# Nine turns of expert blocks written out instead of eight, and the last blocks in order of filling

## The chip, the cores and the metric

The kernel runs on one core of a Trainium2 chip. The metric is the device time of one execution in microseconds (us), and lower is better. Everything about time below comes from one profiled execution of the kernel before and from its three timed runs.

## The reference

The reference is one transformer layer: layernorm, linear attention with residual, layernorm, then a mixture of 16 experts of which each token takes two, with residual. In float32, for 16 batches of 256 tokens with 128 features:

```
x = x + attention(layernorm(x))
probs = softmax(layernorm(x) @ router_w)          # 16 experts
w, idx = top_k(probs, 2)                          # 4096 tokens * 2 choices = 8192 rows
for each expert e: hidden = silu(xe @ gate_w[e]) * (xe @ up_w[e]);  out = hidden @ down_w[e]
x = x + sum over a token's two choices of w * out # choices past an expert's capacity get w = 0
```

## The kernel before, in words

**Stages.** The attention goes through the 16 batches one after another. For each batch the tokens are normalised, routed, and written by GpSimd (POOL) into a table in HBM, `xbuf` (in the trace `expert_rows`), one region of rows for each expert: 64 indirect DMAs of 128 rows each (L414). Then come the blocks: a block is 128 consecutive rows of one expert. A turn is eight blocks (`U = 8`), worked in four pairs.

**One pair of blocks.** SyncE (SP) loads the rows (`load_turn`, tile `xe`). TensorE (PE) transposes them (L1198), ScalarE (ACT) copies them (`xeT`), PE multiplies with gate and up weights (L1215), ACT takes silu (`sg`), VectorE (DVE) multiplies (`hidden`, L887, tile `hT`), PE multiplies with the down weights (L1227), ACT copies the result to `ye`, and POOL scatters the 128 result rows of each block to `y2` (in the trace `expert_results`) with one indirect DMA (L428, `scatter_turn`). DVE also copies the eight experts' weights for the turn (`weights`, L862, tile `ew`) and makes the scatter's row numbers (`targets`, L880, tile `dst`). The engines work in software pipeline: at step m of `in_turns`, pair m is transposed, pair m-1 goes through gate, up and `hidden`, pair m-2 through down.

**Rings.** `ye` and `dst` have 16 slots (`YR`), `xe` and `ew` eight (`XR`, `WR`). `slot_of` gives the slot: `(8 * i + u) % ring` in a turn that is written out, but plain `u`, 0 to 7, in a turn of the loop. Before DVE writes `dst` and before ACT writes `ye`, they wait until the scatter that last used the slot has landed (semaphores `d_ye`, one for each slot). The count to wait for is made by `landed`.

**Static and looped turns.** The 8192 rows make 64 full blocks if every expert's share divides by 128; shares don't, so there are more blocks, and their number is known only at run time. `STATIC = 8` turns are written out, and the rest runs in a loop with the turn number in a register (`Fori`), on every engine. The loop tests at its end, so its body runs at least once. The number of turns is worked out on DVE (`blocks`, `turns_i`) and is at least `MINTURNS = 9`. For the inputs of this case, counted from the reference, there are 71 blocks: 16 first blocks, 39 more full ones and 16 last blocks, one for each expert, that are partly filled. They fit into nine turns of 72 places, the last place empty. An empty place reads spare rows whose target is past the end of `y2`, so that the scatter writes nothing.

**Order of the blocks.** First blocks, full blocks level by level, then the last blocks by expert number. `active` marks which blocks exist, `cum` counts them (a scan on DVE, L828), and from them come tables of row numbers (`row_i`) and experts (`eblk`).

**Reading back.** A batch's output is x plus two weighted rows for each token. `read_back(turn)` on SP waits until the scatters of that turn and the one ahead of it have landed, and reads the batches listed in `SOON` (`yg`). DVE adds them (`add_batch`, four instructions at L279 for a batch), and ACT or SP writes them out. If one of those batches had rows in a later block (`limit`, `over`), all would be read again. The other batches are read at the end, each when the number of landed blocks (`b_landed`, which PE counts up after it has done all its turns) has reached that batch's last block (`last_i`). Batch 15 goes last, through a loop of its own (L377, L935, L593).

The lines that the change and the steps touch:

```
    SOON = {1: (0, 1), 3: (2, 3, 4), 5: (5, 6, 7)}
...
            for i in range(FIRSTS, STATIC):
...
                load_turn(i, table_of(sp, row_i, later(i), SPARE))
...
            store(1)
            read_back(5)
            with sp.Fori(STATIC, turns_of(sp)) as i:
                load_turn(i, table_of(sp, row_i, later(i), SPARE))
            store(3)
```

Of the kernel before, what the change touches and what calls it, by code (L numbers as in the profile page):

```python
# [6 lines left out]
BLK = 128  # L7
# [9 lines left out]
def linear_attention_moe(nc, x, w_qkv, w_out, b_out, router_w, gate_w, up_w, down_w,  # L17
# [17 lines left out]
    I32, U32 = mybir.dt.int32, mybir.dt.uint32  # L35
# [26 lines left out]
    STATIC = K * NTOK // BLK // U  # L62
    MINTURNS = STATIC + 1
# [3 lines left out]
    NL = LEV * E  # L67
    XR, YR, WR = 8, 16, 8
    HALF = NT // 2

    SOON = {1: (0, 1), 3: (2, 3, 4), 5: (5, 6, 7)}
# [5 lines left out]
    with ExitStack() as ctx:  # L77
# [38 lines left out]
        step_f = sb("step_f", [P, LEV])  # L116
        rowc_i = sb("rowc_i", [P, NL], I32)
        rowc = sb("rowc", [P, NL + E])
# [46 lines left out]
        active = sb("active", [P, NL + E])  # L165
        ones_l = sb("ones_l", [P, NL + E])
        cum = sb("cum", [P, NL + E])
        rowv = sb("rowv", [P, NL + E])
        match = sb("match", [P, NL + E])
# [121 lines left out]
        def _(sp):  # L291
# [70 lines left out]
            store(1)  # L362
            read_back(5)
            with sp.Fori(STATIC, turns_of(sp)) as i:
# [74 lines left out]
        def _(act):  # L439
# [141 lines left out]
            for g in SOON[5]:  # L581
# [17 lines left out]
        def _(dve):  # L599
# [166 lines left out]
            nc.vector.tensor_scalar(step_f[:, :], step_i[:, :], float(BLK - 1), None, ALU.add).then_inc(c_dve, 1)  # L766
            nc.vector.tensor_copy(rowc[:, 0:NL], rowc_i[:, :]).then_inc(c_dve, 1)
# [6 lines left out]
            dve.wait_ge(c_dve, 14 + len(SOON))  # L774
# [46 lines left out]
            nc.vector.tensor_tensor(active[:, NL:], cnt, whole[:, :], ALU.is_gt).then_inc(T["left"], 1)  # L821
            nc.vector.tensor_tensor(rowc[:, NL:], whole[:, :], rowc[:, 0:E], ALU.add).then_inc(T["starts"], 1)
            dve.wait_ge(d_ew, 48)

            def places():
                dve.wait_ge(T["left"], 1)
# [5 lines left out]
                nc.vector.tensor_scalar(blocks[:, :], cum[:, NL + E - 1:], float((MINTURNS - FIRSTS) * U), None, ALU.max).then_inc(T["blocks"], 1)  # L832
# [56 lines left out]
            def blocks_of_batches():  # L889
# [6 lines left out]
                                        step_f[0:NB, :].unsqueeze(2).to_broadcast([NB, LEV, E]), ALU.is_gt)  # L896
                nc.vector.tensor_tensor(ahead[:, NL:], c, whole[0:NB, :], ALU.is_gt).then_inc(T["in_batch"], 1)

            def last_blocks():
# [3 lines left out]
                dve.wait_ge(T["last_in"], 1)  # L903
# [389 lines left out]
```

## Time and profile before

| | |
|---|---|
| median of three runs | 222.68 us (220.94 to 223.64) |
| the profiled execution | 222.13 us |
| its span, first to last instruction | 220.2 us |
| POOL busy | 139.1 us, 63% |
| DVE busy | 155.1 us, 70% |
| PE busy | 153.6 us, 70% |

The span leaves 1.93 us of the profiled execution's own time outside the first and last instruction. Times in the rows are us from the start of the span. A busy share is an average over the attention and the expert part, which have different limits.

### The profile page before, as it was taken

Reading aid. Unit: us, or ns where it says so; the run is one execution under the profiler, and the core shown is the slowest. Engines: PE = TensorE matmul, PEld = TensorE weight load, DVE = VectorE, ACT = ScalarE, POOL = GpSimd, SP = SyncE. Lnnn points to the kernel's source line nnn. Section 1 sums busy time; section 2 is a strip of 40 time slices with the busy share of each in tenths; the row PEclk is TensorE's granted clock in tenths of the full one; section 3 lists DMA queues with packets and bytes.
Section 4 is the critical chain, followed back from the end, with each engine's and each line's share of the span. In section 5 each row is a group of like instructions: output and inputs, shape, how many; then the busy total and the mean of one; then the engine's idle time right before and its main releaser. Section 6 shows DMA issues by size and latency. Waiting matters only on the chain.

```text
span 220.2 us, 4297 instructions
## 1 busy us (share of the span) xinstructions
PE 153.6 (70%) x949; PEld 129.3 (59%) x949; DVE 155.1 (70%) x752; ACT 98.9 (45%) x317; POOL 139.1 (63%) x154
## 2 busy tenths in 40 slices
PE   8686688879867898664599979966586961980000
PEld 8464567758745667443499969856476850770000
DVE  5688777876698766897576678976775781466643
ACT  4647535465665545634646446543343520240000
POOL 4001676556577775777777787777777777777700
PEclk9969555555599655996569999999998898596555
DMA  3799811011111114311233655557366417517663
GB/s 73 208 299 291 253 39 48 26 42 43 51 38 59 51 50 103 95 48 48 70 91 98 166 137 146 146 172 191 100 179 207 122 48 236 165 32 206 192 189 108
DMA packets 33144, 26.79 MB, mean 122 GB/s; under 512 B 4668, under 2 KB 29505, under 8 KB 33120
## 3 DMA queue, kind: packets, MB, share of 16 engines
q1 hardware_dynamic: 24944, 16.35, 27.8%
q0 software_dynamic: 4352, 8.47, 11.6%
q10 hardware_dynamic: 3824, 1.71, 2.8%
q8 instruction: 8, 0.13, 0.3%
q14 instruction: 16, 0.13, 0.2%
HBM read 14.57 MB, written 12.47 MB: 123 GB/s over the span
## 4 chain that ended last, share of the span: by engine, by line
PE 37%; DVE 13%; POOL 12%; ACT 11%; DMA 11%; issue 9%; SPq 3%; DVEq 1%; POOLq 1%; ACTq 1%; PEldq 0%
POOL expert_results L428 12%; PE bank L1215 10%; PE bank L1101 7%; PE bank L1116 6%; PE bank L1227 4%; DMA expert_results<-ye,dst 4%; ACT xn L464 4%; DMA xs<-in_L_attn_x_dram 3%; PE bank L1086 3%; PE bank L1198 3%; DVE ksb L630 3%; DVE xa L653 2%; PE bank L1092 1%; DVE st L605 1%; DMA wqkv_sb<-in_L_attn_W_qkv_dram 1%
## 5 line engine op out<-in xcount | busy, mean ns | idle before, releaser
L414 POOL DMA_INDIRECT expert_rows<-xf,slots x64 | 63.5, 992 | 46.7 <-ACT xf L498 23.0
L428 POOL DMA_INDIRECT expert_results<-ye,dst x72 | 73.0, 1014 | 22.5 <-issue 19.2
L1215 PE MATMUL bank<-xeT,ew 128*128 128x128 f32 x224 | 33.1, 294 | 3.0 <-issue 2.2
L1215 PEld LDWEIGHTS bank<-xeT,ew 128*128 128x128 f32 x224 | 29.6, 206 | 5.7 <-issue 4.8
L560 ACT ACTIVATE sg<-bank 128x256 f32<-128x256 f32 x36 | 13.8, 383 | 26.6 <-PE bank L1215 26.6
L1101 PE MATMUL bank<-ksb,xn 128*128 128x128 f32 x64 | 15.4, 380 | 13.3 <-DVE ksb L630 13.3
L887 DVE TENSOR_TENSOR hT<-sg,bank 128x256 f32<-128x256 f32 x36 | 14.9, 413 | 13.5 <-ACT sg L560 13.1
L880 DVE TENSOR_SCALAR dst<-xe,eblk 128x1 uint32<-128x1 f32 x56 | 13.7, 264 | 13.2 <-DMA expert_results<-ye,dst 8.5
L1198 PE MATMUL bank<-ident,xe 128*128 128x128 f32 x72 | 16.0, 312 | 9.5 <-DMA xe<-expert_rows 9.1
L1101 PEld LDWEIGHTS bank<-ksb,xn 128*128 128x128 f32 x64 | 11.6, 256 | 18.2 <-DVE ksb L630 17.4
L1227 PE MATMUL bank<-ew,hT 128*128 128x128 f32 x112 | 18.4, 288 | 5.2 <-DVE hT L887 5.2
L1116 PE MATMUL bank<-ms,qsb 128*128 128x145 f32 x64 | 18.2, 428 | 4.7 <-ACT ms L457 4.2
L862 DVE COPY ew<-ew_sb 128x384 f32 x56 | 19.2, 383 | 2.1 <-PE bank L1227 1.1
L555 ACT ACTIVATE xeT<-bank 128x256 f32<-128x256 f32 x36 | 13.6, 380 | 12.9 <-PE bank L1198 12.6
L571 ACT ACTIVATE ye<-bank 128x256 f32<-128x256 f32 x36 | 13.8, 384 | 12.0 <-PE bank L1227 8.9
L1227 PEld LDWEIGHTS bank<-ew,hT 128*128 128x128 f32 x112 | 15.2, 196 | 6.4 <-DVE hT L887 5.2
L1116 PEld LDWEIGHTS bank<-ms,qsb 128*128 128x128 f32 x64 | 13.4, 278 | 6.6 <-ACT ms L457 6.2
L1198 PEld LDWEIGHTS bank<-ident,xe 128*128 128x128 f32 x72 | 10.0, 160 | 11.0 <-issue 5.8
L464 ACT ACTIVATE xn<-xs,nb,rs 128x127 f32<-128x127 f32 x32 | 13.9, 481 | 1.8 <-DVE nb L615 1.5
L457 ACT ACTIVATE gsb<-bank 128x128 f32<-128x128 f32 x16 | 4.4, 277 | 22.4 <-PE bank L1101 22.4
L1086 PE MATMUL bank<-wall,xnT 128*128 128x144 f32 x64 | 14.4, 363 | 0.0
L498 ACT ACTIVATE xf<-xa,nb,rs 128x128 f32<-128x128 f32 x32 | 13.9, 484 | 0.5 <-DVE nb L671 0.3
(172 smaller groups left out, 304.8 us busy)
## 6 DMA issues: line engine op xcount, KB each, us to landing
xe<-expert_rows SPq DMA_DIRECT2D x72, 65.0 KB, 2.1
yg<-expert_results SPq DMA_DIRECT2D x16, 256.0 KB, 2.8
xs<-in_L_attn_x_dram SPq DMA_DIRECT2D x2, 768.0 KB, 8.0
out_dram<-yg ACTq DMA_DIRECT2D x11, 128.0 KB, 2.0
expert_results<-ye,dst POOLq DMA_INDIRECT x72, 2.6
expert_rows<-tailrows SPq DMA_DIRECT2D x17, 65.0 KB, 5.5
expert_rows<-xf,slots POOLq DMA_INDIRECT x64, 2.3
out_dram<-yg SPq DMA_DIRECT2D x5, 128.0 KB, 2.0
```

Source lines behind the costliest of these rows:

```text
L414: nc.gpsimd.indirect_dma_start(out=xbuf, out_offset=bass.IndirectOffsetOnAxis(ap=slots[:, col:col + 1], axis=0), in_=xf[:, t, :], in_offse ...
L428: nc.gpsimd.indirect_dma_start(out=y2, out_offset=bass.IndirectOffsetOnAxis(ap=dst[:, v:v + 1], axis=0), in_=ye[:, v, :], in_offset=None, ...
L464: ins = nc.scalar.activation(xn[:, q % XNR, j, 1:], xs[:, t, 1:D], ACT.Identity, bias=nb1[:, t:t + 1], scale=rs1[:, t:t + 1])
L498: ins = nc.scalar.activation(xf[:, t, 0:D], xa[:, t, 0:D], ACT.Identity, bias=nb2[:, q % R, j:j + 1], scale=rs2[:, t:t + 1])
L862: ins = nc.vector.tensor_copy(ew[:, v, :], ew_sb[:, bass.ds(experts[u], 1), :].rearrange("p o h -> p (o h)"))
L887: nc.vector.tensor_tensor(hT[:, p % 2, :], sg[:, p % 2, :], banks[2 + p % 2][:, 2 * P:4 * P], ALU.mult).then_inc(B["hT"], 1)
L1086: ins = mm(banks[1][:, j * KC:(j + 1) * KC], xnT[:, q % R, j * P:(j + 1) * P], wall[:, D:], start=True, stop=True)
L1101: ins = mm(banks[2][:, 0:D], xn[:, q % XNR, j, :], ksb[:, q % R, j, :], start=(j == 0), stop=(j == TB - 1))
L1116: ins = mm(banks[5][:, j * (DE + 1):(j + 1) * (DE + 1)], qsb[:, q % R, j * P:(j + 1) * P], ms[:, q % R, :], start=True, stop=True)
L1198: ins = nc.tensor.transpose(banks[p % 2][:, u * P:(u + 1) * P], xe[:, v, 0:D], ident[:, :])
L1215: ins = mm(banks[2 + p % 2][:, (2 * c + u) * P:(2 * c + u + 1) * P], weights_of(i, 2 * p + u)[:, c * D:(c + 1) * D], xeT[:, p % 2, u * P:( ...
L1227: ins = mm(banks[4 + p % 2][:, u * D:(u + 1) * D], hT[:, p % 2, u * P:(u + 1) * P], weights_of(i, 2 * p + u)[:, 2 * D:], start=True, stop= ...
```

## The change

The change writes nine turns out in place of eight (`STATIC`), with the loop left behind them. `MINTURNS` keeps its value, nine. With 71 blocks the number of turns is nine, so the loop's one body has turn number 9, the tenth turn, and all its eight places are empty. Since a turn of the loop uses slots 0 to 7, and the ninth written turn (number 8) also uses 64 % 16 = 0 and on, `landed` now rounds up: the tenth turn waits in slots 0 to 7 for the scatters of turn 8. Batches 8, 9 and 10 join the ones read back between the blocks, behind turn 6, and `read_back(5)` now stands behind the loads of turn 8. Batch 5 is added inside turn 8. The last blocks are put in four groups by how full they are, fullest first; for that `active`, `cum` and the other tables have 576 columns in place of 528, and a few small DVE instructions come in. Counted from the reference's inputs, the last blocks of batches 12, 13, 14 and 15 are numbers 71, 71, 71 and 71 before, and 60, 66, 67 and 71 after; those of batches 8, 9 and 10 are 48, 50 and 53 both times.

```diff
-    STATIC = K * NTOK // BLK // U
-    MINTURNS = STATIC + 1
+    STATIC = K * NTOK // BLK // U + 1
+    MINTURNS = STATIC
...
-    SOON = {1: (0, 1), 3: (2, 3, 4), 5: (5, 6, 7)}
+    SOON = {1: (0, 1), 3: (2, 3, 4), 5: (5, 6, 7), 6: (8, 9, 10)}
...
-            return eng.snap(16 * i + 16 * (STATIC * U // ring - STATIC + more))
+            return eng.snap(16 * i + 16 * (-(-STATIC * U // ring) - STATIC + more))
...
-            store(1)
+                if i == 7:
+                    store(1)
             read_back(5)
+            read_back(6)
             with sp.Fori(STATIC, turns_of(sp)) as i:
...
-            for g in SOON[5]:
+            for g in SOON[5] + SOON[6]:
...
-            nc.vector.tensor_tensor(active[:, NL:], cnt, whole[:, :], ALU.is_gt).then_inc(T["left"], 1)
-            nc.vector.tensor_tensor(rowc[:, NL:], whole[:, :], rowc[:, 0:E], ALU.add).then_inc(T["starts"], 1)
+            nc.vector.tensor_tensor(left[:, :], cnt, whole[:, :], ALU.subtract).then_inc(T["left"], 1)
+            nc.vector.tensor_tensor(rowc[:, NL:].rearrange("p (b e) -> p b e", b=LEFTS), whole[:, :].unsqueeze(1).to_broadcast([P, LEFTS, E]),
+                                    rowc[:, 0:E].unsqueeze(1).to_broadcast([P, LEFTS, E]), ALU.add).then_inc(T["starts"], 1)
+            dve.wait_ge(T["left"], 1)
+            nc.vector.tensor_scalar(left_i[:, :], left[:, :], -(BLK + 0.5 + BLK / LEFTS / 2), -LEFTS / BLK, ALU.add, ALU.mult).then_inc(T["left"], 1)
...
+                if now[1] == (8, 3):
+                    add_batch(5)
...
-            for g in range(SOON[5][0], NB - 1):
+            for g in range(SOON[5][1], NB - 1):
                 add_batch(g)
...
-                pe.wait_ge(d_ye[v], 16 * (last_static * U // YR))
+                pe.wait_ge(d_ye[v], 16 * ((last_static * U + YR - 1 - v) // YR))
```

On POOL, before, the last rows of the program are these (DMA is the indirect scatter of one block, `x64` a run of 64 of them):

```order
L414 DMA expert_rows<-xf,slots 131200x130 x64
L428 DMA expert_results<-ye,dst 8704x128 x64
L250 TENSOR_LOAD turns_i
...
L428 DMA expert_results<-ye,dst 8704x128 x2
L426 REGISTER_ALU
L428 DMA expert_results<-ye,dst 8704x128 x2
L426 REGISTER_ALU
L428 DMA expert_results<-ye,dst 8704x128 x2
L426 REGISTER_ALU
L428 DMA expert_results<-ye,dst 8704x128 x2
L436 ISA
L436 COMPARE_AND_BRANCH
```

And with the change:

```order
L421 DMA expert_rows<-xf,slots 131200x130 x64
L435 DMA expert_results<-ye,dst 8704x128 x72
L255 TENSOR_LOAD turns_i
...
L435 DMA expert_results<-ye,dst 8704x128 x2
L433 REGISTER_ALU
L435 DMA expert_results<-ye,dst 8704x128 x2
L433 REGISTER_ALU
L435 DMA expert_results<-ye,dst 8704x128 x2
L433 REGISTER_ALU
L435 DMA expert_results<-ye,dst 8704x128 x2
L443 ISA
L443 COMPARE_AND_BRANCH
```

The body of the loop holds the same eight scatters; 72 stand ahead of it in place of 64.

On DVE, before, this is the end of the loop's body and what follows it (d_ye7 is the landing of slot 7's last scatter, d_yg5 that of batch 5's read):

```order
L880 ISA [waits d_xe6,d_ye6]
L880 TENSOR_SCALAR dst<-xe,eblk 128x1
L880 ISA [waits d_xe7,d_ye7]
L880 TENSOR_SCALAR dst<-xe,eblk 128x1
L885 REGISTER_ALU
L887 TENSOR_TENSOR hT<-sg,bank 128x256 [waits b_sg]
L885 REGISTER_ALU
L887 TENSOR_TENSOR hT<-sg,bank 128x256 [waits b_sg]
L274 ISA
L274 COMPARE_AND_BRANCH
L279 SCALAR_TENSOR_TENSOR yg<-yg,wts,xa 128x128 [waits d_yg5]
```

With the change:

```order
L896 ISA [waits d_xe6,d_ye6]
L896 TENSOR_SCALAR dst<-xe,eblk 128x1
L896 ISA [waits d_xe7,d_ye7]
L896 TENSOR_SCALAR dst<-xe,eblk 128x1
L901 REGISTER_ALU
L903 TENSOR_TENSOR hT<-sg,bank 128x256 [waits b_sg]
L901 REGISTER_ALU
L903 TENSOR_TENSOR hT<-sg,bank 128x256 [waits b_sg]
L279 ISA
L279 COMPARE_AND_BRANCH
L284 SCALAR_TENSOR_TENSOR yg<-yg,wts,xa 128x128 [waits d_yg6]
```

The adds of nine batches, 6 to 14, stand behind the loop (before, ten: 5 to 14); the waits in the body are now on the scatters of turn 8 (before, on those of turn 6).

On SP the loads of turn 8 stood inside the loop, behind `read_back(5)`. With the change these are the rows between turn 8's last load and the loop's first:

```order
L321 DMA xe<-expert_rows 128x130
L337 TENSOR_LOAD soon_i [waits d_ye8,d_ye7,d_ye9,d_ye6,d_ye10,d_ye5,d_ye11,d_ye4,d_ye12,d_ye3,d_ye13,d_ye2,d_ye14,d_ye1,d_ye15,d_ye0,t_soon]
...
L341 DMA yg<-expert_results 128x2x256
L337 TENSOR_LOAD soon_i [waits d_ye0,d_ye15,d_ye1,d_ye14,d_ye2,d_ye13,d_ye3,d_ye12,d_ye4,d_ye11,d_ye5,d_ye10,d_ye6,d_ye9,d_ye7,d_ye8,t_soon]
...
L341 DMA yg<-expert_results 128x2x256
L255 TENSOR_LOAD turns_i [waits t_tables]
L371 UNCONDITIONAL_BRANCH
```

Both groups of three reads (`yg`) moved ahead of the loop's loads and behind those of turn 8.

## Rows read from the trace of the kernel before

**Rows 1.** The costliest groups: busy us, mean ns of one, idle before, releaser.

```profile
L428 POOL DMA_INDIRECT expert_results<-ye,dst x72 | 73.0, 1014 | 22.5 <-issue 19.2
```

**Rows 2.** Timeline of POOL: start us, duration us, line, operation, idle before it.

```profile
114.50 1.24 POOL L428 DMA_INDIRECT expert_results<-ye,dst  x1 [0.86 <-ACT ye L571]
116.05 0.97 POOL L428 DMA_INDIRECT expert_results<-ye,dst  x1 [0.30 <-issue]
...
199.13 1.01 POOL L428 DMA_INDIRECT expert_results<-ye,dst  x1 [0.30 <-ACT ye L571]
...
205.58 0.97 POOL L428 DMA_INDIRECT expert_results<-ye,dst  x1 [0.30 <-issue]
...
208.13 0.97 POOL L428 DMA_INDIRECT expert_results<-ye,dst  x1 [0.30 <-issue]
```

**Rows 3.** Timeline of SP's DMA issues in the last 45 us.

```profile
180.59 1.54 SPq L336 DMA_DIRECT2D yg<-expert_results  x3
183.92 4.59 SPq L316 DMA_DIRECT2D xe<-expert_rows  x8
```

**Rows 4.** Timeline of ACT from 176 us.

```profile
193.78 0.38 ACT L571 ACTIVATE ye<-bank 128x256 f32<-128x256 f32 x1
...
218.07 0.41 ACTq L593 DMA_DIRECT2D out_dram<-yg  x1
```

**Rows 5.** The chain that ended last, from 206 us: start, us, what.

```profile
208.13 2.07 DMA expert_results<-ye,dst
...
211.29 0.38 SPq L371
...
213.24 2.66 DMA yg<-expert_results
...
215.91 0.02 SPq L379
```

**Rows 6.** The same chain at 163 us, where DVE waits for a landing.

```profile
163.73 4.00 DMA expert_results<-ye,dst
...
168.02 0.42 DVE hT L887
168.44 0.04 issue
168.48 0.81 PE bank L1227 x4
169.29 0.43 PE bank L1198 x2
169.72 1.71 PE bank L1215 x8
```

**Rows 7.** Timeline of DVE at the end.

```profile
197.37 0.61 DVE L279 SCALAR_TENSOR_TENSOR yg<-yg,wts,xa 128x128 f32<-128x128 f32 x2
...
199.47 0.61 DVE L279 SCALAR_TENSOR_TENSOR yg<-yg,wts,xa 128x128 f32<-128x128 f32 x2
...
211.90 0.61 DVE L279 SCALAR_TENSOR_TENSOR yg<-yg,wts,xa 128x128 f32<-128x128 f32 x2 [3.89 <-DMA yg<-expert_results]
...
214.77 0.61 DVE L279 SCALAR_TENSOR_TENSOR yg<-yg,wts 128x128 f32<-128x128 f32 x2
216.35 0.64 DVE L935 SCALAR_TENSOR_TENSOR yg<-yg,wts,xa  x2 [0.97 <-SPq L379]
```

**Rows 8.** Timeline of PE and SP from 197 us: last matmuls, reads behind them.

```profile
197.75 0.68 PE L1227 MATMUL bank<-ew,hT 128*128 128x128 f32 x4 [0.93 <-DVE hT L887]
198.88 12.79 SPq L371 DMA_DIRECT2D yg<-expert_results  x7
209.32 2.35 SPq L371 DMA_DIRECT2D yg<-expert_results  x3
```

**Rows 9.** Stretches: busy us and count of each engine, granted clock, DMA share, GB/s.

```profile
187.00:191.00 4.00, 3.32 (x13) 2.61 (x14) 1.69 (x6) 0.77 (x2) 3.09 (x4) 0.50 0.63 171
195.00:199.00 4.00, 2.51 (x19) 2.00 (x17) 2.66 (x10) 1.80 (x5) 2.93 (x3) 1.00 0.15 46
203.00:209.00 6.00, 0.00 (x0) 0.00 (x0) 3.35 (x12) 0.00 (x0) 4.75 (x5) 0.50 0.67 205
```

**Rows 10.** Groups of DVE instructions in the tables, and of weight copies.

```profile
L862 DVE COPY ew<-ew_sb 128x384 f32 x56 | 19.2, 383 | 2.1 <-PE bank L1227 1.1 <-issue 0.8
...
L828 DVE TENSOR_TENSOR_SCAN cum<-ones_l,active 128x528 f32<-128x528 f32 x1 | 1.3, 1251 | 0.0
...
L821 DVE TENSOR_TENSOR active<-bank,whole 128x16 f32<-128x16 f32 x1 | 0.2, 165 | 0.0
```

More of the change, by code:

```diff
@@ L164, in linear_attention_moe @@
         whole = sb("whole", [P, E])
[L165 to L169, printed above, removed]
+        left = sb("left", [P, E])
+        left_i = sb("left_i", [P, E], I32)
+        active = sb("active", [P, NL + LCOLS])
+        ones_l = sb("ones_l", [P, NL + LCOLS])
+        cum = sb("cum", [P, NL + LCOLS])
+        rowv = sb("rowv", [P, NL + LCOLS])
+        match = sb("match", [P, NL + LCOLS])
         rowp = sb("rowp", [P, 1])
@@ L820, in _ @@
             dve.wait_ge(T["whole"], 1)
[L821 to L822 removed]
+            nc.vector.tensor_tensor(left[:, :], cnt, whole[:, :], ALU.subtract).then_inc(T["left"], 1)
[3 more added lines that the diff above has]
+            nc.vector.tensor_scalar(left_i[:, :], left[:, :], -(BLK + 0.5 + BLK / LEFTS / 2), -LEFTS / BLK, ALU.add, ALU.mult).then_inc(T["left"], 1)
+            dve.wait_ge(T["left"], 2)
+            nc.vector.tensor_tensor(active[:, NL:].rearrange("p (b e) -> p b e", b=LEFTS),
+                                    iota_e[:, 1:LEFTS + 1].unsqueeze(2).to_broadcast([P, LEFTS, E]),
+                                    left_i[:, :].unsqueeze(1).to_broadcast([P, LEFTS, E]), ALU.is_equal).then_inc(T["left"], 1)
             dve.wait_ge(d_ew, 48)
             def places():
[L826 removed]
+                dve.wait_ge(T["left"], 3)
                 dve.wait_ge(T["active"], 1)
@@ L831, in places @@
                 dve.wait_ge(T["cum"], 1)
-                nc.vector.tensor_scalar(blocks[:, :], cum[:, NL + E - 1:], float((MINTURNS - FIRSTS) * U), None, ALU.max).then_inc(T["blocks"], 1)
+                nc.vector.tensor_scalar(blocks[:, :], cum[:, NL + LCOLS - 1:], float((MINTURNS - FIRSTS) * U), None, ALU.max).then_inc(T["blocks"], 1)
             def rows_of_places():
@@ L895, in blocks_of_batches @@
                 nc.vector.tensor_tensor(ahead[:, 0:NL].rearrange("p (b e) -> p b e", b=LEV), c.unsqueeze(1).to_broadcast([NB, LEV, E]),
-                                        step_f[0:NB, :].unsqueeze(2).to_broadcast([NB, LEV, E]), ALU.is_gt)
-                nc.vector.tensor_tensor(ahead[:, NL:], c, whole[0:NB, :], ALU.is_gt).then_inc(T["in_batch"], 1)
+                                        step_b[0:NB, :].unsqueeze(2).to_broadcast([NB, LEV, E]), ALU.is_gt)
+                nc.vector.tensor_tensor(ahead[:, NL:].rearrange("p (b e) -> p b e", b=LEFTS), c.unsqueeze(1).to_broadcast([NB, LEFTS, E]),
+                                        whole[0:NB, :].unsqueeze(1).to_broadcast([NB, LEFTS, E]), ALU.is_gt).then_inc(T["in_batch"], 1)
             def last_blocks():
@@ L903, in last_blocks @@
                 dve.wait_ge(T["last_in"], 1)
+                nc.vector.tensor_tensor(ahead[:, NL:], ahead[:, NL:], active[0:NB, NL:], ALU.mult).then_inc(T["last_in"], 1)
+                dve.wait_ge(T["last_in"], 2)
                 nc.vector.tensor_reduce(last[0:NB, :], ahead[:, :], AX, ALU.max).then_inc(T["last"], 1)
```

10 lines of the change are left out of this document (7 added, 3 removed).

## The prediction

> **What bounds the kernel now.** I read first the costliest groups, then POOL's timeline, then the chain at the end. POOL spends 73.0 us on 72 scatters [rows 1]. Its timeline shows the first of them at 114.50 us and the last at 208.13, and each one between starts 0.30 us behind the one before it, whatever releaser is named [rows 2]. So from 114.5 us on POOL sets the pace: 1.28 us for a block (0.97 and 0.30), 94.6 us in all, and the other engines follow it. The chain by line shows much PE and DVE there, but it follows only the releaser that was nearest; the 0.30 us gaps, the same with and without a wait, say that POOL was never short of work. For instance the first result of turn 8 is ready at 193.78 [rows 4], five us before POOL comes to it at 199.13 [rows 2].
>
> Behind the last scatter stands a tail of 11.1 us: landing at 210.2, three reads that SP issues 0.98 us apart ((2.35 - 0.38) / 2), the read of batch 15 at 213.24, its landing, two pairs of sums, the write at 218.07 and 2.15 us to the end at 220.2 [rows 4, 5, 7, 8]. So only two things are worth time here: the number of scatters, and what stands between the last useful landing and the end.
>
> **The change part by part.**
>
> Loads of turn 8 ahead of the read back: before, they are issued at 183.92, behind the reads at 180.59 [rows 3], and PE stands idle for them. Since POOL comes to turn 8 only at 199.13, this idle time is worth nothing, and moving the loads gives nothing. What each queue is moved past: SP passes three reads (1.54 us) and then three more, and the wait for turn 6's landings, at about 190 us (its last scatter starts nine places before 199.13, at 187.6, and lands some 2 us later). The tenth turn's loads come after that, at about 193 to 198 us, ten us before they are needed.
>
> Tables in DVE: two small instructions more (0.165 us each by the nearest row), two that grow from 16 to 64 columns, one more product in `last_blocks`, and 528 columns become 576 in some seven instructions; the scan takes 1.251 us, so 9% of it is 0.11 us, and all together some 1 us [rows 10]. None stands ahead of POOL's first wait: POOL is busy with the rows of the attention until 113.64 us (114.50 less its idle 0.86) [rows 2], and DVE's part of pair 0 is a product that waits for ACT. I take 0, between 0 and 0.5 us.
>
> Fullest first: batches 12, 13 and 14 have their last block at 60, 66 and 67 in place of 71. Before, their reads stand in a row from 209.32 to 211.29 and batch 15's at 213.24 [rows 5, 8]. If everything else stayed, the last read could go at about 209.4, and 3.8 us would fall away.
>
> The empty tenth turn: POOL gets eight more scatters. An empty one costs the same: place 72 before is such a one, the row at 208.13 with 0.97 us, and it lands after 2.07 us [rows 2, 5]. 8 by 1.28 is 10.2 us, from 209.4 to 219.6, and landing at about 220.5. That alone is no later than the end is now.
>
> But DVE, PE and ACT go through the body in order too. DVE can't make the target of the tenth turn's place 7 before the scatter of turn 8's place 7 has landed, at 210.2 (208.13 and 2.07) [rows 5]. Queued behind that wait on DVE are the sums of nine batches, 6 to 14; on PE, the counting of landed blocks, for which SP's reads of batches 11 to 15 wait; on ACT, the writes of batches 5 to 14. Before, the same waits were for turn 6's scatters, and DVE's adds behind the loop began at 197.37 [rows 7].
>
> DVE's way through: from a landing to the end of the next `hT` takes 0.71 us (163.73 + 4.00 = 167.73, to 168.44) [rows 6]. That gives 210.9 for pair 2. Pair 3's `hT` needs gate and up of pair 3, which stand on PE behind down of pair 1, which needs pair 1's `hT`. Pair 1's comes with the landing of place 5: 205.58 + 2.07 + 0.71 = 208.4 [rows 2, 5, 6]. Then down 0.81, gate and up 1.71 [rows 6], silu 0.4 and `hT` 0.42 with gaps of some 0.2: 211.9. This uses durations at the slow clock, since PE does next to nothing around it: where PE is idle, as at 203 to 209, the granted clock is 0.50, that is 1.2 GHz, and it is still 0.50 at 187 to 191, just after an idle stretch; in the busy stretch at 195 to 199 it is 1.00 [rows 9]. At the fast clock, with half the 2.5 us of matmuls on this way, it would be 210.9 + 0.42 = 211.3, since pair 2's `hT` is then the later one.
>
> The sums: two batches take 199.47 - 197.37 = 2.10 us without a wait [rows 7], so nine take 9.45, from 211.9 to 221.35. Are their rows there? Batches 6 to 10 are read by 196 us. PE's last matmuls start at about 211.95. Before, the first read behind them went 1.13 us after their start (197.75 to 198.88) [rows 8]; now PE passes some more counts, so 1.6 us: 213.6. Then 14.6, 15.6, 16.5 at 0.98 us each for batches 12, 13, 14, and batch 15 1.95 us later (211.29 to 213.24), at 218.5, landing 2.66 us later at 221.1 [rows 5, 8]. All are there when DVE comes to them, batch 15 included. So DVE is the bound of the tail, by a small margin.
>
> From the end of batch 14 to the end of the span: before 214.77 + 0.61 = 215.38 to 220.2, 4.8 us [rows 7]. Of that 0.5 us may have been a wait for the read (215.91) [rows 5]; so 4.3 to 4.8. I take 4.8, as DVE has also a register to load there.
>
> Sum: 221.35 + 4.8 = 226.2 us of span, 6.0 more than 220.2. With 1.93 us around it 228.1, against 222.13 in the profiled execution. That one lies 0.55 us under the median, so against the median of 222.68 it is 228.7; I say 228.5, 2.6% slower. Two per cent, 4.5 us, is about what a measurement of this kernel can tell from no change.
>
> What the pages add. Weight copies of DVE lie beside POOL: each 383 ns [rows 10]. Before, eight lie at 183 to 195 us, and POOL's scatters there keep 0.97 to 1.00 us, four of them in four us at 187 to 191, 3.09 us in all [rows 9]. The Trainium skill, SBUF — State Buffer, "SBUF: two separate sides", says that a float32 copy of VectorE holds the port pair that GpSimd needs for descriptors, and the other one fully blocks. By that rule the eight copies more, which now lie beside turn 8's scatters, would put its end off by up to 8 by 0.383 = 3.1 us. The row shows nothing of it here, so it is a rival and not a term.
>
> **The rivals.**
>
> *Only POOL's tail counts.* If DVE and PE get through the tenth turn early (the wait falls on turn 7's scatters, or the four pairs come in time to hide), the sums are done before 219, and the end is POOL's: 219.6, landing 220.5, PE's last waits, about 221 of span; 222.9, or 223.4 on the median. Against it: the program's ring and count name turn 8's slots.
>
> *Faster.* The body of the loop isn't entered, or costs nothing, and what is left is the 3.8 us between the reads: span 216.4, 218.9 on the median. Against it: the test stands at the body's end, and so it must run.
>
> *Turn 8's scatters end later.* POOL's eight scatters lengthen beside the eight copies by up to 3.1 us, from 0.97 to 1.35 us each, or the last one lands after 4.00 us as the one at 163.73 did [rows 6] in place of 2.07. That makes up to 3.1 us more, 231.6. For the first speaks nothing in the rows; against the second, that no batch is read there any more.
>
> *In between.* The tail's 4.3 in place of 4.8, the fast clock (0.6) and landings that overlap sums better: 226 to 227.
>
> **How the numbers follow.** The forecast has 0.66 with its own range from 226.5 to 230.5 (DVE free at 211.3 to 212.5, nine batches at 1.05 to 1.2 us, tail 4.3 to 4.8); in between 0.08; POOL's tail 0.13; later turn 8 0.08; faster 0.05. From 223.0 to 231.5 leaves out the faster case and a little above, and takes in all else. The bound of slower by over 2% is 227.1: the forecast but for a tenth of it, and the later case, give 0.67; same is 0.28; faster 0.05.
>
> **What would show it.** In the changed profile: 80 scatters, 0.30 us apart, the 72nd still starting at about 208, the last at about 218.4. DVE's target instructions wait on `expert_results` landings between 200 and 210, and its first add behind the loop starts at about 212 and nine batches follow without a gap. SP's first read behind the blocks goes at about 213.6, not 198.9. PE's clock is 0.50 in that stretch. I'd be wrong if adds stand before 210 us behind the loop, or POOL's pace in the blocks isn't 1.28 us, or the end follows POOL's last landing at once.

## The result, and the profile after

| | before | after |
|---|---|---|
| median of 10 timed runs | 222.83 us (220.94 to 224.77) | 232.67 us (227.72 to 235.12) |
| profiled execution | 222.13 us | 233.38 us |
| its span | 220.2 us | 231.6 us |
| first scatter of results starts | 114.50 | 113.98 |
| last scatter of results starts | 208.13 | 221.84 |
| POOL's closing DRAIN ends | 217.03 | 231.39 |
| ACT's closing DRAIN ends | 220.00 | 228.24 |

The change makes the kernel slower. Of the twelve executions of after (the ten in the table and two more) ten lie between 232.0 and 235.2 us. The ratio of the comparison, 1.027 with the interval 1.019 to 1.036, rests on the two others (227.72 and 229.24 us), in which the mean granted TensorE clock was 0.84 and 0.88 in place of 0.76 to 0.80. A repetition on another chip gave 1.061 (1.056 to 1.067). The medians lie 4.4% apart here and 4.9% there. The forecast, 228.5, fits the first ratio (1.027 by 222.68 is 228.8), but that is luck: at clocks near those two (0.84 and 0.86) the kernel before took 218.23 and 217.91 us on the chips of the experiments, again some 10 us less. Against the median of after the forecast is 4 us short, and that median lies above its whole range, 223.0 to 231.5. So the sign was right and somewhat more than half of the size (5.8 of 9.8 us between the medians), and some 4 us are missing. What follows finds them.

The first row to read is the costliest group. It has eight scatters more than [rows 1], but the mean also rose, from 1014 to 1060 ns.

```profile
L435 POOL DMA_INDIRECT expert_results<-ye,dst x80 | 84.8, 1060 | 24.8 <-issue 22.2
```

The timeline of POOL in after says where that comes from. These rows answer to [rows 2]; the columns are the same.

```profile
113.98 1.44 POOL L435 DMA_INDIRECT expert_results<-ye,dst  x1 [0.76 <-ACT ye L578]
...
207.80 0.97 POOL L435 DMA_INDIRECT expert_results<-ye,dst  x1 [0.30 <-ACT ye L578]
...
212.91 1.07 POOL L435 DMA_INDIRECT expert_results<-ye,dst  x1 [0.30 <-issue]
214.28 4.68 POOL L435 DMA_INDIRECT expert_results<-ye,dst  x1 [0.30 <-issue]
219.27 0.97 POOL L435 DMA_INDIRECT expert_results<-ye,dst  x1 [0.30 <-issue]
...
221.84 0.98 POOL L435 DMA_INDIRECT expert_results<-ye,dst  x1 [0.30 <-issue]
```

The 72nd scatter, the last one that writes anything, starts at 207.80, as before. Eight empty ones follow at the same pace, and one of them, at 214.28, takes 4.68 us, 3.7 more than the others.

The timeline of DVE in after (it answers to [rows 7]) shows the tenth turn's waits, the end of the loop and the sums behind it.

```profile
201.67 0.27 DVE L896 TENSOR_SCALAR dst<-xe,eblk 128x1 uint32<-128x1 f32 x1 [6.49 <-DMA expert_results<-ye,dst]
...
210.12 0.27 DVE L896 TENSOR_SCALAR dst<-xe,eblk 128x1 uint32<-128x1 f32 x1 [0.75 <-DMA expert_results<-ye,dst]
...
211.40 0.42 DVE L903 TENSOR_TENSOR hT<-sg,bank 128x256 f32<-128x256 f32 x1 [0.64 <-ACT sg L567]
211.74 0.61 DVE L284 SCALAR_TENSOR_TENSOR yg<-yg,wts,xa 128x128 f32<-128x128 f32 x2
...
217.51 0.61 DVE L284 SCALAR_TENSOR_TENSOR yg<-yg,wts 128x128 f32<-128x128 f32 x2
219.55 0.61 DVE L284 SCALAR_TENSOR_TENSOR yg<-yg,wts,xa 128x128 f32<-128x128 f32 x2 [1.43 <-DMA yg<-expert_results]
```

The sums run from 211.74 to 218.12 without a gap, and the long scatter ends at 218.96, 0.84 us after them. Behind the blocks SP reads (it answers to [rows 3, 8]) and ACT writes (to [rows 4]):

```profile
190.51 1.52 SPq L341 DMA_DIRECT2D yg<-expert_results  x3
193.83 4.58 SPq L321 DMA_DIRECT2D xe<-expert_rows  x8
...
213.86 5.01 SPq L378 DMA_DIRECT2D yg<-expert_results  x4
220.92 0.40 SPq L384 DMA_DIRECT2D yg<-expert_results  x1
```

```profile
213.09 4.40 ACTq L590 DMA_DIRECT2D out_dram<-yg  x6
218.15 5.88 ACTq L593 DMA_DIRECT2D out_dram<-yg  x4
226.28 0.41 ACTq L600 DMA_DIRECT2D out_dram<-yg  x1
```

After its last instruction each engine has a DRAIN, and the program ends when all have finished. Their rows in after (count, duration in ns as min/median/max, first and last start in us):

```profile
L79 POOLq DRAIN  x1: 16482/16482/16482, 214.9 to 214.9; - x1
...
L79 ACTq DRAIN  x1: 8/8/8, 228.2 to 228.2; - x1
```

The same rows of before, which the prediction had not read:

```profile
L77 POOLq DRAIN  x1: 16858/16858/16858, 200.2 to 200.2; - x1
...
L77 ACTq DRAIN  x1: 8/8/8, 220.0 to 220.0; - x1
```

```profile
218.49 3.96 DMA yg<-expert_results
```

From the end of the last scatter to the end of the DRAIN it is 7.93 us before (209.10 to 217.03) and 8.57 in after (222.82 to 231.39).

With that the 11.4 us of span add up: first scatter 0.5 earlier; eight scatters at 1.28, 10.2; the long one, 3.7; what is left over between the first scatter and the last, 0.3; DRAIN 0.6 longer; less the 3.0 us by which it was hidden: -0.5 + 10.2 + 3.7 + 0.3 + 0.6 - 3.0 = 11.3.

### The profile page after: what moved, and what is told of

It is laid out like the page before. It is cut to its first block, busy times and chain, and to the rows that moved or that the text cites. A ratio compares the mean times of both kernels' runs of the same rounds, so it can differ in the third digit from the quotient of the medians.

```text
span 231.6 us, 4522 instructions
## 1 busy us (share of the span) xinstructions
PE 160.8 (69%) x1005; PEld 135.2 (58%) x1005; DVE 162.2 (70%) x777; ACT 103.1 (45%) x329; POOL 150.9 (65%) x162
## 4 chain that ended last, share of the span: by engine, by line
PE 31%; DVE 17%; POOL 12%; issue 11%; ACT 10%; DMA 8%; SPq 4%; DVEq 1%; ACTq 1%; PEldq 0%; POOLq 0%; PEld 0%
POOL expert_results L435 12%; PE bank L1236 8%; PE bank L1122 6%; PE bank L1137 6%; ACT xn L471 4%; DMA xs<-in_L_attn_x_dram 3%; PE bank L1248 3%; DVE ksb L637 3%; DVE xa L660 3%; PE bank L1219 2%; DMA yg<-expert_results 2%; PE bank L1107 2%; DVE st L612 1%; PE bank L1113 1%; DMA xe<-expert_rows 1%
## 5 line engine op out<-in xcount | busy, mean ns | idle before, releaser
L435 POOL DMA_INDIRECT expert_results<-ye,dst x80 | 84.8, 1060 | 24.8 <-issue 22.2
L1236 PE MATMUL bank<-xeT,ew 128*128 128x128 f32 x256 | 38.5, 298 | 5.8 <-ACT xeT L562 2.6
L1236 PEld LDWEIGHTS bank<-xeT,ew 128*128 128x128 f32 x256 | 34.5, 209 | 9.0 <-issue 5.5
L567 ACT ACTIVATE sg<-bank 128x256 f32<-128x256 f32 x40 | 15.3, 383 | 32.4 <-PE bank L1236 32.4
L896 DVE TENSOR_SCALAR dst<-xe,eblk 128x1 uint32<-128x1 f32 x64 | 15.6, 264 | 19.8 <-DMA expert_results<-ye,dst 19.4
L1248 PE MATMUL bank<-ew,hT 128*128 128x128 f32 x128 | 21.7, 294 | 6.2 <-DVE hT L903 6.0
L903 DVE TENSOR_TENSOR hT<-sg,bank 128x256 f32<-128x256 f32 x40 | 16.5, 413 | 12.9 <-ACT sg L567 12.4
L1219 PE MATMUL bank<-ident,xe 128*128 128x128 f32 x80 | 17.8, 312 | 10.3 <-DMA xe<-expert_rows 9.6
L878 DVE COPY ew<-ew_sb 128x384 f32 x64 | 22.4, 390 | 2.7 <-issue 2.2
L1248 PEld LDWEIGHTS bank<-ew,hT 128*128 128x128 f32 x128 | 17.8, 202 | 8.3 <-DVE hT L903 6.6
L562 ACT ACTIVATE xeT<-bank 128x256 f32<-128x256 f32 x40 | 15.1, 380 | 14.6 <-PE bank L1219 14.5
```

Of the source, the lines that this page charges most:

```text
L435: nc.gpsimd.indirect_dma_start(out=y2, out_offset=bass.IndirectOffsetOnAxis(ap=dst[:, v:v + 1], axis=0), in_=ye[:, v, :], in_offset=None, ...
L878: ins = nc.vector.tensor_copy(ew[:, v, :], ew_sb[:, bass.ds(experts[u], 1), :].rearrange("p o h -> p (o h)"))
L896: ins = nc.vector.tensor_scalar(dst[:, w:w + 1], xe[:, r, FIRST:FIRST + 1], expert_of(i, u), xe[:, r, TOKEN:TOKEN + 1], ALU.not_equal, ALU ...
L903: nc.vector.tensor_tensor(hT[:, p % 2, :], sg[:, p % 2, :], banks[2 + p % 2][:, 2 * P:4 * P], ALU.mult).then_inc(B["hT"], 1)
L1219: ins = nc.tensor.transpose(banks[p % 2][:, u * P:(u + 1) * P], xe[:, v, 0:D], ident[:, :])
L1236: ins = mm(banks[2 + p % 2][:, (2 * c + u) * P:(2 * c + u + 1) * P], weights_of(i, 2 * p + u)[:, c * D:(c + 1) * D], xeT[:, p % 2, u * P:( ...
```

## The experiments

Three theories, as the expectations number them. Theory 1 is the prediction's: DVE, held by the landings of turn 8, sets the end with its sums. Theory 2: POOL sets it, with 80 scatters and the DRAIN behind them. Theory 3, on the long scatter: DVE's run of sums without a gap holds it up. Kernels named with the same chip are set against the same executions of before. Medians are over all executions of a kernel.

**e1: the tenth turn in the other half of the rings.** Its waits are then for turn 7, not 8.

```diff
-            return (U * i + u) % ring if isinstance(i, int) else u
+            return (U * i + u) % ring if isinstance(i, int) else u + ring - U
...
-            return eng.snap(16 * i + 16 * (-(-STATIC * U // ring) - STATIC + more))
+            return eng.snap(16 * i + 16 * (STATIC * U // ring - STATIC + more))
...
-                    pe.wait_ge(d_ye[u], landed(pe, i, u, YR, 1))
+                    pe.wait_ge(d_ye[YR - U + u], landed(pe, i, u, YR, 1))
```

> The changed kernel, but the looped turn uses slots 8 to 15 of the ring, so that its waits are on the scatters of turn 7 in place of turn 8. Theory 1 (the prediction's: DVE, held by turn 8's landings, and its nine batches of sums set the end): DVE leaves the loop some 8 us earlier, at about 203, the sums wait only for the reads, and the end goes to about 218 us of span, 220 us. Theory 2 (POOL sets the end: its closing DRAIN ended 8.9 us after the start of the last scatter before, 208.13 to 217.03, and 9.55 us after it in the changed kernel, 221.84 to 231.39, behind everything else): DVE is free as early, and the time still is that of a last scatter at 218.4 and 8.9 us more, 227.5 us of span, 229.4 us; a little less only if the 4.68 us scatter goes.

Measured: 235.08 us (232.63 to 237.54), before 223.36 on this chip (218.23 to 226.06). The profile of e1, POOL and the DRAINs:

```profile
212.13 4.68 POOL L435 DMA_INDIRECT expert_results<-ye,dst  x1 [0.30 <-issue]
...
224.83 0.97 POOL L435 DMA_INDIRECT expert_results<-ye,dst  x1 [0.30 <-issue]
```

```profile
L79 POOLq DRAIN  x1: 21895/21895/21895, 212.5 to 212.5; - x1
...
L79 ACTq DRAIN  x1: 8/8/8, 225.6 to 225.6; - x1
```

DVE is free of the loop at 209.58, 2.2 us earlier than in after; both theories had said about 203, but now the turn's loads (issued from 196.60 on) and ACT's `sg` held it. SP's last read goes at 218.55 in place of 220.92. ACT's DRAIN ends 2.6 us earlier. Yet the kernel isn't faster, since POOL's ends at 234.38. In this execution the first scatter came 1.5 us later than in after, and the way from it to the last was 1.5 us longer. Theory 1 (220 us) falls: the wait it names is real, and taking most of it away gives nothing. Theory 2 has the right end, but its 229.4 us is missed by 5.7: the long scatter stayed (3.7), and the first scatter came late.

**e2: the loop is entered only if there is a tenth turn.** The same edit on all five engines; the loop for POOL stands for all:

```diff
-            with pool.Fori(STATIC, turns) as i:
-                scatter_turn(i)
+            with pool.If(turns > STATIC):
+                with pool.Fori(STATIC, turns) as i:
+                    scatter_turn(i)
```

> The changed kernel with the loop entered only if there is a tenth turn, so that the empty turn is gone on every engine. Theory 1: the end is what the last reads give, 216.4 us of span, 218.3 us. Theory 2: the last scatter is back at 208.1, its DRAIN ends at 217.1, about 217.3 us of span, 219.2 us. Both say faster than before by 1 to 2%; a rival, that nine turns written out and the tables of 576 columns cost something by themselves, says 222 us or more.

Measured: 223.71 us (221.77 to 225.85). The whole loss is gone with the empty turn. But both theories had forecast a gain (218.3 and 219.2 us), and nothing is won over before (223.36 on this chip), although only batch 15 still waits for the last block. The profile of e2 shows why, on POOL and on the DRAINs:

```profile
198.81 3.88 POOL L439 DMA_INDIRECT expert_results<-ye,dst  x1 [0.30 <-issue]
203.00 0.98 POOL L439 DMA_INDIRECT expert_results<-ye,dst  x1 [0.30 <-issue]
```

```profile
L79 POOLq DRAIN  x1: 24887/24887/24887, 197.3 to 197.3; - x1
...
L79 ACTq DRAIN  x1: 8/8/8, 221.6 to 221.6; - x1
```

There is a long scatter again, now in turn 8, while DVE sums batches 6 to 10 from 196.51 to 201.84. It ends at 202.69, 0.85 us after the sums. The last scatter starts at 213.34 in place of 208.13; 2.9 us of that are the long scatter, and 1.1 the first scatter, which came at 115.58. POOL's DRAIN ends at 222.23, just behind ACT's at 221.58. The rival of the expectation, that the ninth written turn and the wider tables eat up the gain, fits this number too; e6 decides against it.

**e3: before, with eight empty scatters behind POOL's loop.** Nothing else waits for them. POOL waits for their landing ahead of its DRAIN. `far` is a row number past the end of `y2`; the tile `zeros` is what they would write.

```diff
+            for u in range(U):
+                nc.gpsimd.indirect_dma_start(
+                    out=y2, out_offset=bass.IndirectOffsetOnAxis(ap=far[:, 0:1], axis=0),
+                    in_=zeros[:, :], in_offset=None,
+                    bounds_check=last_result, oob_is_err=False).then_inc(d_sc_early, 16)
+            pool.wait_ge(d_sc_early, 16 * (EARLY * TB * K + U))
```

> The kernel before, with eight scatters put behind the loop on POOL alone, all of whose 128 targets are out of range, with no other engine waiting for them; POOL waits for their landing. Theory 1: they start at 209.4 and land by 220.5, so the span grows by half a us, 222.7 us. Theory 2: the last one starts at 218.4 and the DRAIN ends 8.9 us after it, 227.5 us of span, 229.4 us, 3.3% slower.

Measured: 233.1 us (230.23 to 235.04), about after's loss, with none of after's other parts. The end of POOL and the DRAINs in e3:

```profile
218.77 0.97 POOL L441 DMA_INDIRECT expert_results<-zeros,far  x1 [0.30 <-issue]
```

```profile
L77 ACTq DRAIN  x1: 8/8/8, 220.8 to 220.8; - x1
L77 POOLq DRAIN  x1: 8567/8567/8567, 221.1 to 221.1; - x1
```

ACT, with the last output written, is done at 220.8 (220.0 in before). POOL's DRAIN starts only then, when all scatters have landed, and still takes 8.57 us. So it is no wait for transfers under way. Theory 2 holds: the last empty scatter, not the last read or sum, sets the end. Its number was 229.4 us; the added wait for the landings puts the DRAIN's end 9.93 us behind the last scatter's (219.74 to 229.67) in place of after's 8.57, so some 1.4 us of e3's loss are its own.

**e4: the sums of batches 6 to 10 ahead of the loop,** in place of behind it.

```diff
                 if now[1] == (8, 3):
-                    add_batch(5)
+                    for g in range(5, 11):
+                        add_batch(g)
...
-            for g in range(SOON[5][1], NB - 1):
+            for g in range(NSOON, NB - 1):
```

> The changed kernel with the sums of batches 6 to 10 ahead of the loop on DVE, behind batch 5's, where DVE waits for turn 8's landings anyway. Theory 1: 5.25 us of sums leave the stretch behind the wait, but the reads of batches 11 to 15 stay where they are, so the end comes 2 to 3 us earlier. Theory 2: without a lengthened scatter nothing changes, 229.4 us. Theory 3 (the 4.68 us scatter at 214.28 is held by DVE's sums, which run without a gap from 211.74 to 218.12): the long scatter goes, and with it the executions above 231 us.

Measured: 235.2 us (233.98 to 235.92). DVE's run of sums now lies from 198.15 to 204.54, and POOL's long scatter has moved with it:

```profile
200.73 0.98 POOL L435 DMA_INDIRECT expert_results<-ye,dst  x1 [0.30 <-issue]
202.01 3.37 POOL L435 DMA_INDIRECT expert_results<-ye,dst  x1 [0.30 <-issue]
```

It ends at 205.38, 0.84 us after the run. Behind the loop, where the run was before, no scatter is longer than 1.15 us. The expectation under theory 3, that the long scatter goes, failed; it moved with the sums, which speaks for the theory all the same. POOL loses the time either way; here it also delays turn 8, and with it the reads.

**e5: after, with gaps between the sums.** DVE waits after each batch for its own last sum.

```diff
             for g in range(SOON[5][1], NB - 1):
                 add_batch(g)
+                dve.wait_ge(f_out, TB * (g + 1))
```

> After, but behind the loop VectorE waits after each batch of sums until the last instruction of that batch has finished (a wait on its own semaphore f_out), so that its sums don't follow each other without a gap. Theory 3 (an unbroken run of two-input sums holds up one scatter of GpSimd until 0.85 us after the run's end; in after it ran 4.68 us instead of about 1): no scatter longer than about 2 us behind the loop, last scatter starts near 218.5 to 219 instead of near 222, GpSimd's closing DRAIN ends near 228, the run takes 229 to 230 us. Rival, the scatter is long for a reason of its own (its landing, its queue): one scatter of 3 to 5 us stays, and the time is that of after, 232 to 234 us.

Measured: 230.75 us (226.59 to 234.84, four executions), before 223.6 on this chip (217.91 to 226.93). The sums of e5 have gaps of some 0.03 us (208.52 + 0.61 = 209.13 to 209.16):

```profile
208.52 0.61 DVE L284 SCALAR_TENSOR_TENSOR yg<-yg,wts 128x128 f32<-128x128 f32 x2
209.16 0.61 DVE L284 SCALAR_TENSOR_TENSOR yg<-yg,wts,xa 128x128 f32<-128x128 f32 x2
```

And POOL's scatters beside them:

```profile
209.52 1.10 POOL L435 DMA_INDIRECT expert_results<-ye,dst  x1 [0.30 <-issue]
...
213.57 1.14 POOL L435 DMA_INDIRECT expert_results<-ye,dst  x1 [0.30 <-issue]
215.01 0.97 POOL L435 DMA_INDIRECT expert_results<-ye,dst  x1 [0.30 <-issue]
```

The long scatter is gone. In this execution the granted TensorE clock was high (0.855 in the mean) and the first scatter came at 110.45, 3.5 us earlier than in after, so its 226.59 isn't to be set against 233.38. From the first scatter to the last it is 104.6 us, against 107.9 in after and 107.6 in its repetition: 3.0 to 3.3 us less, as theory 3 asks for. POOL's DRAIN (211.53 + 13.03 = 224.56) and ACT's (224.43) then end together. The median lies just above the 229 to 230 that were expected, and two of the four executions lie where after lies; whether they had a long scatter no profile tells. So the profile shows the scatter gone, and the gain in time is not shown by this run alone.

**e6: guard and gaps together.**

> Both changes together: the loop is entered only if a tenth turn has blocks (on every engine), and VectorE waits for its own sums after each batch. With the loop guarded alone the last scatter started at 213.3 and GpSimd's DRAIN ended at 222.2, with one scatter of 3.88 us. Theory 3: without that scatter the last one starts at 209.5 to 210.5, the DRAIN ends near 218.5 to 219.5, and the end falls to whichever is last of it and ScalarE's DRAIN (221.6 in the guarded run): 220 to 222.5 us, one per cent or so under before. Rival, the sums have nothing to do with it: 223.7 us, as with the guard alone.

Measured: 220.57 us (218.92 to 222.36, six executions), before 223.6 on the same chip. No scatter behind the blocks is longer than 1.1 us, the last one starts at 208.69. The DRAINs of e6:

```profile
L79 POOLq DRAIN  x1: 22146/22146/22146, 195.4 to 195.4; - x1
...
L79 ACTq DRAIN  x1: 8/8/8, 217.4 to 217.4; - x1
```

POOL's ends at 217.59. Against e2, which lacks only the gaps, it is 3.1 us less in the median (two chips, and the executions hardly overlap) and 4.5 us less from first to last scatter (93.3 against 97.8), of which the long scatter makes 2.9; where the other 1.6 lie is open. The time is in theory 3's range, and its last scatter and DRAIN come 0.8 and 0.9 us earlier than the ranges it gave (209.5 to 210.5, 218.5 to 219.5). The rival, that the sums have nothing to do with it, had said 223.7.

**e8: gaps in before,** the same line behind its `add_batch`.

> Before, with VectorE's wait for its own sums after each batch behind the loop. There the run of sums without a gap was only 3.2 us and the scatter it met ended at 201.45, at most 0.4 us late; GpSimd's DRAIN ended 3 us ahead of ScalarE's. Both theories: no change, 221 to 224 us, within 1% of before; theory 3 also says that no scatter behind the loop is longer than 1.1 us. If the waits cost VectorE something that the end sees (some 0.1 us a batch, eleven of them), 224 to 225.

Measured: 223.13 us (219.43 to 224.94), before 223.6 on the same chip: no difference, as expected. Before has only 3.2 us of sums without a gap, 197.37 to 200.60, and the scatters beside them took 1.01 us at most.

**e9: e6 with the last blocks by the experts' numbers again.** All experts with rows left fall in one group.

```diff
-            nc.vector.tensor_scalar(left_i[:, :], left[:, :], -(BLK + 0.5 + BLK / LEFTS / 2), -LEFTS / BLK, ALU.add, ALU.mult).then_inc(T["left"], 1)
+            nc.vector.tensor_scalar(left_i[:, :], left[:, :], 0.0, None, ALU.is_gt).then_inc(T["left"], 1)
```

> The guarded loop and the gaps between the sums, with the last blocks in the order of the experts' numbers again, as before (the four groups by filling become one). It tells what the new order is worth. In the guarded kernel with gaps the last read went at 210.4 and ScalarE's DRAIN ended at 217.4, GpSimd's at 217.6. If the order pays: batches 12 to 15 have their last block at 71 again, four reads 0.98 us apart behind the landing at about 210.7, batch 15's at about 214, 3.5 us later than now, ScalarE's DRAIN at 220.5 to 221, the run 222 to 223.5 us, as before. If it doesn't, since GpSimd's DRAIN closes the kernel anyway: 220 to 221 us, and ScalarE's DRAIN still ends by 218.

**e10: e6 with batches 8 to 10 read behind the blocks again.**

```diff
-    SOON = {1: (0, 1), 3: (2, 3, 4), 5: (5, 6, 7), 6: (8, 9, 10)}
+    SOON = {1: (0, 1), 3: (2, 3, 4), 5: (5, 6, 7)}
...
-            read_back(6)
...
-            for g in SOON[5] + SOON[6]:
+            for g in SOON[5]:
```

> The guarded loop and the gaps, with batches 8, 9 and 10 read behind the blocks again instead of between them. If the early reads are worth nothing, since SyncE's reads behind the blocks wait for the last landings anyway: three more reads at 196 to 199, sums of 8 to 10 a little later, last read still near 210.4, 220 to 221 us. If the reads push each other back (0.98 us each in SyncE's queue, and the sums queue up behind them): up to 3 us later, 223.5 us.

Measured, on one chip with before at 223.45 us (219.95 to 224.8): e9 224.59 (219.54 to 225.45), e10 220.88 (218.76 to 223.21). SP's reads at the end of e9:

```profile
202.12 11.77 SPq L382 DMA_DIRECT2D yg<-expert_results  x4
215.49 0.40 SPq L388 DMA_DIRECT2D yg<-expert_results  x1
```

and of e10:

```profile
194.13 11.26 SPq L381 DMA_DIRECT2D yg<-expert_results  x7
209.98 0.41 SPq L387 DMA_DIRECT2D yg<-expert_results  x1
```

From the last scatter's start to batch 15's read it is 5.4 us in e9, 2.2 in e10 and 1.7 in e6; to the end of ACT's DRAIN 12.7, 9.3 and 8.7. So the order by filling, the one thing in which e9 differs from e6, is worth 4.0 us behind the last scatter, and 4.0 in the medians of two chips (3.7 against e10 on the same chip). The three reads moved ahead are worth nothing that shows in the times: 220.88 us without them, 220.57 with them.

**e7 and e11: before, with 24 and with 16 empty scatters,** as e3, one execution each, to see how the DRAIN grows.

> Before, with 24 scatters of which every row is out of range (nothing is written) behind GpSimd's loop, and a wait until all have landed, ahead of the closing DRAIN: 160 indirect DMAs in all, where before has 136 and after 144. The DRAIN took until 7.9 us after the last scatter's end with 136 and 8.6 with 144. If each indirect DMA adds 0.08 us to it: 9.8 to 9.9 us after the last scatter's end. If it is a matter of steps or of what stands before it: 8.6 us.

> Before with 16 empty scatters behind GpSimd's loop and a wait for their landing: 152 indirect DMAs. GpSimd's closing DRAIN took 8.57 us from its start with 8 empty ones (144) and 7.91 with 24 (160), so that a fixed share for each DMA is out. If it alternates with the number of DMAs modulo 16 it is 7.9 here, as with 136; if it falls with the number, between 7.9 and 8.6.

Measured: 250.81 and 245.38 us. POOL's DRAIN in e7 (160 indirect DMAs):

```profile
L77 POOLq DRAIN  x1: 7913/7913/7913, 240.7 to 240.7; - x1
```

and in e11 (152):

```profile
L77 POOLq DRAIN  x1: 9220/9220/9220, 234.0 to 234.0; - x1
```

Both expectations failed. With 136, 144, 152 and 160 indirect DMAs it takes 7.9, 8.6, 9.2 and 7.9 us (the first from the last scatter's end, the others from the DRAIN's own start; counted from the last scatter's end it is 7.9 in e2, e6, e8, e9 and e10, which have 136, and 8.6 in after, e1, e4, e5 and e12, which have 144). It grows by 0.65 us for eight more and then falls back. That could be a cycle of 24, but four points don't show one; the law stays open. For the kernel it is 8 to 9 us that nothing in the program shortened.

**e12: after once more,** unchanged.

> After, unchanged, beside before on the chip of this group. Theory 3: in the profile one scatter of 3.5 to 5 us ends 0.8 to 0.9 us after VectorE's run of sums without a gap behind the loop, and GpSimd's DRAIN ends last, 8.5 to 8.6 us after the last scatter's end; 232 to 234 us. Rival, the long scatter was a disturbance of the one execution in which it was seen: it is missing here, with the same time.

Measured: 234.29 us (232.91 to 235.17), the ratio 1.061 given above. The median is 0.3 us above the range expected, and the long scatter is there again. In this profile the sums run from 212.15 to 217.48:

```profile
214.96 3.37 POOL L435 DMA_INDIRECT expert_results<-ye,dst  x1 [0.31 <-issue]
```

The scatter ends at 218.33, 0.85 us after them, and the DRAIN at 230.93. So the long scatter is no accident of one execution. Five profiles (after twice, e1, e2, e4) have a run of sums without a gap of 5.3 us or more behind the blocks or in turn 8, and each has one scatter of 3.37 to 4.68 us there, which ends 0.84 to 0.85 us after the run. Of the four with a run of 3.2 us, one does (e3: the run ends at 199.72, a scatter of 2.06 us at 200.57) and three don't (before, e7, e11); second runs of that length in e3 and e11 hold none. None of the five kernels with gaps (e5, e6, e8 to e10) does.

Is it enough that DVE works without a pause, whatever it does? After answers that itself, early in the blocks, with copies, targets and products. Most of these read one tile of SBUF, or one of SBUF and a bank of PSUM (`hT`); only one short row of 0.22 us (`wraw`) reads two of SBUF. The columns are those of [rows 9]:

```profile
138.50:145.00 6.50, 6.15 (x50) 5.37 (x48) 6.50 (x21) 3.53 (x11) 4.98 (x6) 1.00 0.57 155
```

DVE is busy for all of the 6.5 us, and no scatter beside it takes more than 0.99 us. So work without a pause is not enough by itself, and what the runs of sums have beyond it is their two inputs in SBUF. Elsewhere among such mixed work single scatters are longer, up to 1.99 us (e9 at 180.18, beside one batch's sums and copies); what lengthens these was not looked into.

## Why the prediction was right in its sign and short in its size

**The body of the tenth turn runs, with eight scatters more on POOL.** Right. e2 takes it away and the whole loss goes; e3 adds the scatters alone to before and about the whole loss comes.

**DVE's way through the turn.** Right: free at 211.74 where 211.9 was forecast, with waits on `expert_results` from 201.67 on, and SP's first read at 213.86 where 213.6 was. PE's granted clock there was the low one, 0.50, that is 1.2 GHz, as this stretch of after shows, which answers to the last of [rows 9]:

```profile
203.00:209.00 6.00, 5.02 (x22) 4.78 (x23) 3.62 (x12) 1.15 (x3) 4.56 (x5) 0.50 0.04 8
```

PE works here (5.02 us, before 0.00) on blocks that hold nothing. But this way was taken for the bound, and it is not (e1).

**The reads and sums behind it.** The first step held, the later ones were too quick. The first six batches took 6.38 us, 1.06 each, as forecast. Then DVE waited three times for rows (1.43, 0.41 and 0.24 us). The reads went at 213.86, 214.85, 216.19 and 218.49 where 213.6, 14.6, 15.6 and 16.5 were forecast, batch 15's at 220.92 in place of 218.5, and the four landed after 2.9 to 4.9 us, not 2.66. Beside them stand six writes by ACT from 213.09, which had gathered behind ACT's own part of the tenth turn, 128 KB each. With them the stretch has a DMA share of 0.70:

```profile
213.00:219.00 6.00, 0.00 (x0) 0.00 (x0) 5.12 (x20) 0.31 (x1) 5.66 (x2) 0.77 0.70 194
```

That the writes slow the reads is argued and wasn't tried. From the third on the reads did not wait for landings: PE had counted all 72 blocks by 215.8. Between two reads SP loads the next batch's last block number (`last_i`) into a register; the shortest of these loads took 0.28 us, the one ahead of the read at 218.49 this long:

```profile
216.61 1.27 SPq L377
```

In sum ACT's DRAIN ends at 228.24 where the forecast's span was 226.2.

**"landing at about 220.5. That alone is no later than the end is now."** This is the first of two steps that failed. The rival *Only POOL's tail counts* gave 221 us of span for the scatters alone, as if the program ended with the last landing. With the forecast's own last scatter at 218.4 the DRAIN would have ended at 218.4 + 0.97 + 8.6 = 228.0, later than the 226.2 that was named; with the 7.93 us that before shows, at 227.3. Its row stood in the profile of before, three us under cover of the reads and the write. The working added up the tail on the path that was last, and never asked what else had to end and by how much it was hidden.

**"8 by 1.28 is 10.2 us".** This is the second step that failed, and the larger one: it held for seven of the eight empty scatters. The rival *Turn 8's scatters end later* had a price near the truth, up to 3.1 us, and the wrong partner. It looked at the weight copies. The copies of the tenth turn do lie beside turn 8's scatters, as these rows of DVE show:

```profile
205.65 0.76 DVE L878 COPY ew<-ew_sb 128x384 f32 x2
...
208.16 0.80 DVE L878 COPY ew<-ew_sb 128x384 f32 x2
```

But the scatters at 205.25, 206.53 and 207.80 take 0.97 us each, so these copies cost nothing. What holds a scatter up are the sums. Each reads two tiles of SBUF, and behind the empty turn twelve pairs of them stood in a row beside scatters that the forecast let run at 1.28 us. That moved the last scatter from 218.0 (207.80 + 8 by 1.28) to 221.84. It is also what put POOL last by so much: 3.7 us earlier its DRAIN would have ended at 227.7, half a us ahead of ACT's, and in e5, without the long scatter, the two do end together. The Trainium skill, SBUF — State Buffer, "SBUF: two separate sides", counts among what takes the shared port pair a VectorE operation with two SBUF inputs, against a GpSimd operation that reads SBUF, and says that the pair is an exclusive lock. Here the traces agree: 2.06 to 4.68 us for one scatter until the run is over, 0.97 to 1.14 once there are gaps of 0.03 us (e5, e6). The page speaks of one whole instruction; in these traces a scatter is held over many that follow each other without a gap. What decides which one is held stays open: the first one to three beside a run pass in 0.97 to 1.08 us, and beside most of the runs of 3.2 us none is held. That the port is the reason rests on this fit; the runs show the sums and the gaps.

**Fullest first.** The forecast 3.8 us between the last reads are there (4.0 in e9 against e6). In after they are spent under POOL's tail.

**Reads between the blocks, tables.** Forecast at nothing, and nothing that shows: e10 against e6, and a first scatter at 113.98 (114.50 before).

## What to carry to other kernels

Add up every engine's own end, its DRAIN too, and not only the chain that ended last: work that was hidden by three us became the end here. A turn that is written out ahead of a loop needs a test around the loop, or the loop's one compulsory turn costs its full price. Where GpSimd issues indirect DMAs and sets the pace, keep long unbroken runs of two-input VectorE operations out of its way, or put a short wait in them. The guard and the gaps on top of the change gave 220.6 us (e6), and without the three early reads 220.9 (e10): 1.4% and 1.2% under before in the medians of two chips, with executions that overlap, which is less than this comparison can call faster.

## What the runs showed of the hardware that was not expected

- The last DRAIN of POOL ends 7.93 us (before) and 8.57 us (after) after the end of its last indirect DMA. Where it starts only 1.3 us after that end, with everything landed, its own duration is no shorter (e3: 8.57, e11: 9.22, e7: 7.91).
- A run of two-input sums on DVE without a gap holds one scatter until 0.85 us after its end: each time with runs of 5.3 us and more (3.37 to 4.68 us), in one kernel of four with runs of 3.2 (2.06). 6.5 us of unbroken copies, targets and products hold none (0.99 at most). Gaps of 0.03 us, one a batch, end that.
- An empty scatter, of which every row is out of range, costs POOL 0.97 and 0.30 us like a full one.
